# Moving delta, its product with u, and the split of B and C to other engines in a Mamba phase

### What is the reference?

```python
xx, res = jnp.split(x @ in_w.T, 2, axis=-1)
xx = silu(conv1d(xx) + conv_b)                       # u: 512 channels x 256 tokens
delta, B, C = jnp.split(einsum('bdl,kd->blk', xx, xproj_w), [16, 32], axis=-1)
delta = jax.nn.softplus(delta @ dt_w.T + dt_b)
# per state n of 16: h = exp(delta*A[n]) * h + delta*u*B[n];  y += h*C[n]
y = y + u * D[:, None]
out = (y * silu(res)) @ out_w.T
```

### What was edited?

VectorE's five operations that split B and C are gone. ScalarE rounds B and C to bf16 straight from `G` in slot 9; in slots 13 and 14 PE forms the remainder (dbc minus the parts made so far, the minus in the matrix `less`) in `G`, and ScalarE rounds it into the next part. Relu writes into `xx_pad`, which is free by then, the skip product moves from slot 13 to slot 11, softplus moves ahead of `v_neg` in slot 12, and delta and delta\*u go from GpSimd to VectorE.

```diff
             bc3 = [sb(f"bc3{i}", [96, T], BF16) for i in range(2)]
-            bc_mid, bc_rest = sb("bc_mid", [32, T], BF16), sb("bc_rest", [32, T])
+            less = sb("less", [64, 32], BF16)
...
# PE
-                        pe.wait_ge(S("bc"), 4 * ((g + 1) // NS) + 4)
+                        pe.wait_ge(S("bc"), 3 * ((g + 1) // NS) + 3)
...
-                        G.free = S("low"), p + 1
+                        G.free = S("bc"), 3 * p + 1
...
+                    if n in (13, 14) and real(p):
+                        k = n - 13
+                        pe.wait_ge(S("less"), 2)
+                        pe.wait_ge(S("low"), p + 1)
+                        pe.wait_ge(S("bc"), 3 * p + k + 1)
+                        pe.wait_ge(*G.free)
+                        nc.tensor.matmul(G.t[0:32, 0:T], ident[0:32, 0:32], dbc[0:32, :], start=True, stop=False)
+                        nc.tensor.matmul(G.t[0:32, 0:T], less[0:32 * k + 32, :], bc3[p % 2][0:32 * k + 32, :],
+                                         start=False, stop=True).then_inc(S("bc_less"), 1)
+                        G.free = S("bc"), 3 * p + k + 2
...
# VectorE
-                    if n == 10 and real(p):
-                        b3 = bc3[p % 2]
-                        dve.wait_ge(S("low"), p + 1)
-                        nc.vector.tensor_copy(b3[0:32, :], dbc[0:32, :]).then_inc(S("bc"), 1)
-                        dve.wait_ge(S("bc"), 4 * p + 1)
-                        nc.vector.tensor_tensor(bc_rest[:, :], dbc[0:32, :], b3[0:32, :], ALU.subtract).then_inc(S("bc"), 1)
-                        dve.wait_ge(S("bc"), 4 * p + 2)
-                        nc.vector.tensor_copy(bc_mid[:, :], bc_rest[:, :]).then_inc(S("bc_mid"), 1)
-                        dve.wait_ge(S("bc_mid"), p + 1)
-                        nc.vector.tensor_copy(b3[32:64, :], bc_mid[:, :]).then_inc(S("bc"), 1)
-                        nc.vector.tensor_tensor(b3[64:96, :], bc_rest[:, :], bc_mid[:, :], ALU.subtract).then_inc(S("bc"), 1)
+                    if n == 13 and real(p):
+                        dve.wait_ge(S("softplus"), 2 * p + 2)
+                        dve.wait_ge(S("relu"), 4 * p + 4)
+                        nc.vector.tensor_tensor(delta[p % 2][:, :, :], delta[p % 2][:, :, :], xx_pad[:, :, TAPS - 1:], ALU.add).then_inc(S("delta"), 1)
+                        dve.wait_ge(S("delta"), p + 1)
+                        dve.wait_ge(S("skip"), 4 * p + 4)
+                        dve.wait_ge(S("x_proj"), p + 1)
+                        nc.vector.tensor_tensor(u[p % 2][:, :, :], delta[p % 2][:, :, :], u[p % 2][:, :, :], ALU.mult).then_inc(S("du"), 1)
...
# ScalarE
-                    if n == 12 and real(m):
-                        act.wait_ge(S("neg_v"), m + 1)
-                        act.wait_ge(S("attT"), m - 1)
-                        nc.scalar.activation(v_neg[m % 2][:, :, :], halves(G.t[:, :]), ACT.Copy).then_inc(S("v_neg"), 1)
...
-                        act.wait_ge(S("bc"), 4 * p)
+                        act.wait_ge(S("bc_less"), 2 * p)
                         nc.scalar.activation(dbc[:, :], G.t[0:2 * NS + RANK, 0:T], ACT.Copy).then_inc(S("low"), 1)
+                        act.wait_ge(S("spread_c"), NS * (p - 1))
+                        nc.scalar.activation(bc3[p % 2][0:32, :], G.t[0:32, 0:T], ACT.Copy).then_inc(S("bc"), 1)
...
-                            nc.scalar.activation(work[p % 2][:, d, :], x, ACT.Relu, bias=dt_b[:, d:d + 1]).then_inc(S("relu"), 1)
+                            act.wait_ge(S("conv"), 2 * p + 2)
+                            nc.scalar.activation(xx_pad[:, d, TAPS - 1:], x, ACT.Relu, bias=dt_b[:, d:d + 1]).then_inc(S("relu"), 1)
                     if n == 12 and real(p):
...                      # softplus (Exp, Ln) as before
-                    if n == 13 and real(p):
-                        act.wait_ge(S("delta"), p + 1)
+                    if n == 12 and real(m):
+                        act.wait_ge(S("neg_v"), m + 1)
+                        act.wait_ge(S("attT"), m - 1)
+                        nc.scalar.activation(v_neg[m % 2][:, :, :], halves(G.t[:, :]), ACT.Copy).then_inc(S("v_neg"), 1)
+
+                    if n in (13, 14) and real(p):
+                        k = n - 13
+                        act.wait_ge(S("bc_less"), 2 * p + k + 1)
+                        nc.scalar.activation(bc3[p % 2][32 + 32 * k:64 + 32 * k, :], G.t[0:32, 0:T], ACT.Copy).then_inc(S("bc"), 1)
+                    if n == 11 and real(p):
+                        act.wait_ge(S("u_silu"), p + 1)
                         for d in range(DT):
                             nc.scalar.activation(work[p % 2][:, d, :], u[p % 2][:, d, :], ACT.Copy, scale=skip_w[:, d:d + 1]).then_inc(S("skip"), 1)
...
# GpSimd
-                    if n == 13 and real(p):
-                        pool.wait_ge(S("softplus"), 2 * p + 2)
-                        pool.wait_ge(S("relu"), 4 * p + 4)
-                        nc.gpsimd.tensor_tensor(delta[p % 2][:, :, :], delta[p % 2][:, :, :], work[p % 2][:, :, :], ALU.add).then_inc(S("delta"), 1)
-                        pool.wait_ge(S("delta"), p + 1)
-                        pool.wait_ge(S("skip"), 4 * p + 4)
-                        pool.wait_ge(S("x_proj"), p + 1)
-                        nc.gpsimd.tensor_tensor(u[p % 2][:, :, :], delta[p % 2][:, :, :], u[p % 2][:, :, :], ALU.mult).then_inc(S("du"), 1)
```

More of the change, by code:

```diff
@@ L477, in vector_program @@
                 dve.wait_ge(S("const_dma"), 32)
+                for j in range(2):
+                    nc.vector.tensor_scalar(less[32 * j:32 * j + 32, :], ident[32 * j:32 * j + 32, 32 * j:32 * j + 32], -1.0, None,
+                                            ALU.mult).then_inc(S("less"), 1)
                 dve.wait_ge(S("mamba_dma"), 144)
@@ L605, in scalar_program @@
                         act.wait_ge(S("conv"), 2 * p)
+                        act.wait_ge(S("delta"), p)
                         nc.scalar.activation(xx_pad[:, 2 * j:2 * j + 2, TAPS - 1:], halves(ACC.t[:, :]), ACT.Copy).then_inc(S("in_pad"), 1)
@@ L841, in first_phase @@
                     e.wait_ge(S(f"x2_store{i}"), 8 * BATCH)
-            once = ("u_silu gate_silu x_proj low delta du gated out_proj bc_mid x_proj kept_sum neg_v v_neg cols attT "
+            once = ("u_silu gate_silu x_proj low delta du gated out_proj x_proj kept_sum neg_v v_neg cols attT "
                     "o_proj x1_turned x1T q_proj k_proj v_proj v_added")
             retire({name: BATCH for name in set(once.split())})
+            retire({"bc": 3 * BATCH, "bc_less": 2 * BATCH, "less": 2})
             retire({name: STEPS for name in ("spread_c", "multiplied", "summed", "decay", "scanned", "dbu",
                                              "scores1", "scores2", "nmax", "exp1", "probs")})
-            retire({name: 4 * BATCH for name in ("in_proj", "bc", "abs", "relu", "skip", "v_padded", "valued")})
+            retire({name: 4 * BATCH for name in ("in_proj", "abs", "relu", "skip", "v_padded", "valued")})
+            retire({name: BATCH for name in ("biased", "lse_turned", "lseT", "ln_sums", "v_cols", "x2_turned", "x2T", "rstd_a", "rstd_c")})
+            retire({name: 2 * BATCH for name in ("in_pad", "conv", "dt_proj", "res_in", "softplus", "y_taken", "values_lse", "nlse", "masked",
+                                                 "q_biased", "k_biased", "q_part", "k_part", "q_rest", "k_rest")})
+            retire({"ln_a": 8 * BATCH, "ln_c": 8 * BATCH, "conv_out": 4 * BATCH, "negated": 3 * BATCH})
         ROWS = BATCH * TT
```

### What did one profiled run look like?

The page is one execution under the profiler, slowest core; times in us unless marked ns, Lnnn a source line. Parts: engine busy times, 40 slices in busy tenths (PEclk is TensorE's granted clock), DMA queues, the critical chain, the costliest instruction groups (busy, mean ns, idle before and its releaser), DMA issues.

```text
span 3540.7 us, 51112 instructions
## 1 busy us (share of the span) xinstructions
PE 2758.9 (78%) x17814; PEld 1896.2 (54%) x17814; DVE 2388.1 (67%) x3928; ACT 1809.6 (51%) x4193; POOL 1414.2 (40%) x929
## 2 busy tenths in 40 slices
PE   4788898888888888887669935788888888738980
PEld 3345455544445554444348933566666666627980
DVE  3999999989989998998556553445545455523336
ACT  3566666656666665664436452244453444423435
POOL 2565555556555555655103552112122122241006
PEclk8888898989889898898779965899999999869995
DMA  2033331233332223332224344334344443334224
GB/s 76 30 66 63 66 67 44 57 63 66 69 66 64 45 60 63 66 66 51 39 85 129 121 147 134 80 84 101 89 102 99 95 107 73 89 119 129 78 69 139
DMA packets 303743, 288.35 MB, mean 81 GB/s; under 512 B 78244, under 2 KB 274996, under 8 KB 300420
## 3 DMA queue, kind: packets, MB, share of 16 engines
q1 hardware_dynamic: 290534, 249.68, 29.2%
q0 software_dynamic: 12960, 35.41, 3.4%
HBM read 197.70 MB, written 87.29 MB: 80 GB/s over the span
## 4 chain that ended last, share of the span: by engine, by line
PE 48%; DVE 27%; issue 6%; ACT 5%; DMA 3%; POOL 3%; SPq 1%; DVEq 0%; POOLq 0%; ACTq 0%
DVE hs L487 9%; PE bank L337 6%; PE bank L175 3%; PE bank L183 3%; DVE nmaxC L508 3%; DVE hs L498 2%; DVE topX L1866 2%; PE bank L1785 2%; PE bank L2241 2%; PE bank L2243 2%; PE bank L2242 2%; PE bank L1679 1%; DVE probsC L513 1%; PE bank L1660 1%; PE bank L377 1%
## 5 line engine op out<-in xcount | busy, mean ns | idle before, releaser
L712 POOL TENSOR_TENSOR hs<-u,b_all 128x1024 f32<-128x1024 f32 x256 | 607.0, 2371 | 543.9 <-DVE hs L487 339.9
L487 DVE TENSOR_TENSOR_SCAN hs<-dA,hs 128x1024 f32<-128x1024 f32 x256 | 678.1, 2649 | 65.0 <-ACT dA L586 43.8
L337 PE MATMUL bank<-hs,ident 128*128 128x512 f32 x1024 | 577.3, 693 | 2.0 <-DVE hs L498 2.0
L586 ACT ACTIVATE dA<-delta,w_A_log 128x255 f32<-128x255 f32 x1024 | 433.7, 506 | 81.0 <-DVE hs L487 80.7
L595 ACT ACTIVATE bank<-bank,nmaxC 128x256 f32<-128x256 f32 x512 | 228.3, 446 | 333.8 <-DVE nmaxC L508 333.8
L498 DVE TENSOR_TENSOR hs<-hs,bank 128x1024 f32<-128x1024 f32 x256 | 312.5, 1221 | 25.5 <-DVE hs L487 0.5
L337 PEld LDWEIGHTS bank<-hs,ident 128*128 128x128 f32 x1024 | 203.2, 220 | 168.9 <-issue 155.1
L330 PE MATMUL bank<-bc,consts 96*128 96x256 bf16 x256 | 77.1, 302 | 165.6 <-DVE hs L498 165.0
L508 DVE TENSOR_REDUCE nmaxC<-bank 128x2 f32<-128x512 f32 x256 | 165.2, 685 | 52.2 <-PE bank L290 52.1
L513 DVE TENSOR_TENSOR probsC<-bank,keepT 128x512 f32<-128x512 f32 x256 | 164.2, 683 | 31.3 <-PE bank L298 31.0
L1866 DVE TENSOR_REDUCE topX<-bank 128x3 f32<-128x384 f32 x256 | 130.0, 551 | 72.5 <-PE bank L1650 72.3
(11 more groups left out here) (463 smaller groups left out, 7625.1 us busy)
## 6 DMA issues: line engine op xcount, KB each, us to landing
b_all<-scratch_b SPq DMA_DIRECT2D x64, 512.0 KB, 3.8
sorted_y<-y_tile SPq DMA_DIRECT2D x141, 128.0 KB, 1.7
scratch_q<-q_parts SPq DMA_DIRECT2D x96, 128.0 KB, 2.0
q_packed<-scratch_q SPq DMA_DIRECT2D x96, 128.0 KB, 4.7
scratch_q<-k_parts SPq DMA_DIRECT2D x96, 128.0 KB, 7.2
k_packed<-scratch_q SPq DMA_DIRECT2D x96, 128.0 KB, 5.2
x_tile<-sorted_x SPq DMA_DIRECT2D x71, 128.0 KB, 2.0
ctxT<-in_ctxT SPq DMA_DIRECT2D x32, 256.0 KB, 6.4
```

What stands on the lines that cost most here:

```text
L337: i = nc.tensor.matmul(Y[half].t[:, :], ident[:, :], flat(hs[(g - 1) % 3][:, 2 * half:2 * half + 2, :]), start=state == 0, stop=state == N ...
L487: nc.vector.tensor_tensor_scan(flat(h[:, :, :]), flat(dA[g % 2][:, :, :]), flat(h[:, :, :]), 0.0, ALU.mult, ALU.add).then_inc(S("scanned"), 1)
L586: i = nc.scalar.activation(dA[(g + 1) % 2][:, d, 1:], delta[b % 2][:, d, 1:], ACT.Exp, scale=A[:, d, (g + 1) % NS:(g + 1) % NS + 1])
L712: nc.gpsimd.tensor_tensor(hs[(g + 2) % 3][:, :, :], u[b % 2][:, :, :], b_all[:, (g + 2) % 8, :].unsqueeze(1).broadcast_to([P, DT, T]), ALU ...
```

### What were the times without the change?

| | |
|---|---|
| median of 3 runs | 3561.35 us (3538.15 to 3563.61) |
| profiled execution | 3541.97 us, span 3540.7 us |
| granted TensorE clock, mean | 0.873 of full speed |
| busy, share of the span | PE 78%, DVE 67%, ACT 51%, POOL 40% |
| chain that ended last | PE 48%, DVE 27%, issue 6%, ACT 5%, POOL 3% |
| four skip copies, line 689 (ACT) | 1.69 us together |
| GpSimd's delta, line 753, the first time | 2.36 us, at 54.3 us |

### Did it help?

Change in run time: -0.41%.

| | before | after |
|---|---|---|
| median, 20 runs each | 3556.35 us (3538.15 to 3568.09) | 3542.65 us (3530.86 to 3553.58) |
| ratio of the runs, 95% interval | | 0.9959 (0.9949 to 0.9970) |
| profiled execution, span | 3540.7 us | 3537.4 us |
| start of the last scan (state 255) | 1665.7 us | 1642.6 us |
| mean period, batches 4 to 14 | 103.25 us | 102.67 us |

The change makes the kernel 0.4% faster, about 14 us, where 46 to 51 us were forecast. In the two traces the last scan comes 23.1 us earlier: 3.2 us up to the first scan, 14.3 us in the first four periods (377.7 to 363.4 us), 6.3 us in the next eleven (1135.7 to 1129.4 us), less 0.6 us in the last fifteen slots. What follows the last scan took 1875.0 us in the profiled execution of before and 1894.9 us in that of after.

The account below looks back on a forecast made before the run. VectorE was taken to set the scan phase's pace, PE close behind: 8.6 - 2.4 = 6.2 us a period if VectorE alone limited. About half was expected, 3 us a period (45 us) plus some 5 at the start: 3510 us, 3470 to 3545.

Parts of the forecast that it names:

- Slots 10 to 13 get 0.8 to 0.9 us shorter, because the second dt_proj ends on PE when it did: Second dt_proj ends on PE at 518.50 us whatever VectorE does; slot-13 scan starts near 523.5 instead of 524.3 us.
- The split of B and C is worth little of its 4.1 us: VectorE loses the 4.10 us split before the scan at 514.85 us, but its probs still wait for PE's scores.
- Softplus ahead of v_neg removes the 2.49 us wait of the slot-14 scan: Softplus no longer waits 2.87 us for v_neg's product; slot-14 scan comes near 530.7 instead of 531.6 us.
- The 2.05 us collision of the slot-15 scan with GpSimd goes: Slot-15 scan, 4.34 us beside GpSimd's work against 2.29 us elsewhere, loses about 2.05 us.
- Two operations of 1.22 us come on VectorE: Two added 128x1024 products or sums cost VectorE about 2.4 us a period, just fitting in ahead of the slot-14 scan.
- Some 5 us at the start: At the start, where GpSimd's two operations (2.36 and 2.75 us) stand bare, some 5 us are saved.
- About 3 us in each of 15 periods: In the scan phase, the gains together save about 3 us a period, 45 us.
- VectorE idles for only about 4 us in a period: In one scan-phase period of 102.3 us, VectorE sets the pace and idles only about 4 us.
- The way to slower, PE's remainders holding the scores back: Remainders waiting in slots 13 and 14 delay the next scores, say 5 us a period: about 3590 us; slower had 0.04.

### Why was the prediction wrong?

It forecast 3510 us, about 46 to 51 us less; measured were 3542.65 us against 3556.35, a ratio of 0.9959 (0.9949 to 0.9970). The direction was right, the size was not.

The main cause is TensorE's clock. In slot 10 of each period PE idles 2.46 us for VectorE's copy of `lseTC`; within 0.1 to 2 us of the end of this gap the granted clock falls to 0.50 (1.2 GHz) and stays there for 7 to 17 us, though PE is busy all the time. With 20 spare products in that gap and all else the same, the clock held 1.00 through slots 10 to 12, and the changed kernel took 3494.98 us (ratio 0.9816, 0.9785 to 0.9848), 48 us less than the 3542.65 us without them. Slots 10 to 13 took 24.7 us on average in place of 28.8 us. The Trainium skill, page "TensorE: Matmul & The Clock Gate", Part 1, says: "the default state is throttled, and activity releases the throttle". The trace agrees on the direction: the clock fell behind the idle stretch and came back to 1.00 after 7 to 17 us of work.

The kernel before has the same gap, and its clock falls too. But there VectorE's split of B and C stands in slot 10, and VectorE is busy for nearly all of slots 11 and 12 (in one period 4.63 of 4.73 us and 4.62 of 4.72 us). The change takes the split away, and VectorE waits there for PE: it is busy for 5.14 of 8.46 us and 5.33 of 6.59 us in the same period, PE for all of them.

Step by step:

- *Slots 10 to 13 get 0.8 to 0.9 us shorter, because the second dt_proj ends on PE when it did.* This is the step that failed: on average of batches 4 to 14 they got 1.4 us longer (27.4 to 28.8 us). The forecast took PE's durations from one period of the kernel before, in which the low clock lasted 7 us and the second dt_proj ran at full clock in 1.13 us. In the changed kernel that dt_proj ended 13.4 us behind the start of the slot-10 scan, as before, in three of these eleven periods only. In the other eight, with low clock for 13.5 or 17 us, it took 2.07 us and ended at 15.3 us. In one such period VectorE came 4 us earlier and waited 3.20 us for scores that PE made at half clock. In the kernel before the low stretch was longer than 7 us in three of the eleven. The mean period fell by 0.6 us (103.25 to 102.67), not 3.
- *The split of B and C is worth little of its 4.1 us.* That PE stands behind it was right, and it was worth less than nothing: with the split back on VectorE, and the rest of the change in place, the kernel took 3528.23 us (ratio 0.9921, 0.9893 to 0.9950), against 3542.65 us (0.9959, 0.9949 to 0.9970) without it. Slots 10 to 13 then took 26.8 us, 0.6 us less than before, near what was forecast for the whole change.
- *Softplus ahead of v_neg removes the 2.49 us wait of the slot-14 scan.* Right: the idle time before all scans fell from 65.0 to 6.6 us.
- *The 2.05 us collision of the slot-15 scan with GpSimd goes.* Right for that slot: it went from 6.8 to 4.7 us, the scan from 4.34 to 2.28 us. (Beside that scan stood only GpSimd's product for the next state; its work on u had ended 0.3 us before.) What the forecast left out is that collisions come up elsewhere: with PE late, GpSimd's products run into the scans of slots 11 to 13, which take 1.5 us more in a period than before. The 256 scans together took 678.1 us before and 676.6 us after.
- *Two operations of 1.22 us come on VectorE.* The product took 1.23 us. The sum took 1.22 us where GpSimd's product had just ended, and 1.73 to 2.34 us where it ran beside the sum. The Trainium skill, "GPSIMD Engine Reference", Specifications, names contention on the shared SBUF interface for VectorE operations with two SBUF inputs. The trace agrees: 2.06 us beside GpSimd's product, 1.23 us without it.
- *Some 5 us at the start.* Over-sized: the first scan came 3.2 us earlier.
- *About 3 us in each of 15 periods.* The first four gave 14.3 us together, more than that: 4.6 and 4.9 us in the first two, in which PE has no attention work and no wait for `lseTC` yet, then 3.2 and 1.7 us. The next eleven gave 6.3 us where some 33 us were forecast. In the two traces that is nearly the whole miss.
- *VectorE idles for only about 4 us in a period.* It was busy for 93.9 of the 102.3 us of that period, and so idle for 8.4 us. No term of the sum hangs on this.
- *The way to slower, PE's remainders holding the scores back.* They cost something: with the remainder products left out (and B and C three times as large) the ratio was 0.9906 (0.9871 to 0.9940). But slots 14 and 15, where they could hold scores back, took 4.7 us either way; the difference stands in slots 11 to 13, 21.6 us in place of 23.1 us on average. How it comes about there is not shown.

That the direction came out right is in part luck: in the last eleven periods it hangs on the gain in slots 14 and 15, 2.1 us a period, outweighing a loss in slots 10 to 13, 1.4 us, that was not forecast.

What stays open is why the clock stays low for 7 us in one period and 17 us in the next with the same instructions, and why the longer stretches are more frequent with the split gone; they recur in a cycle of about three periods in both kernels.

### What carries over to other kernels?

Before work is taken off one of two engines that run close together, reckon with the other's durations at half clock as well: here a short idle stretch of PE just ahead of the place turned the engine that had slack into the limit, and the freed time was spent waiting for it. Look at several periods, not one: the period that the forecast was read from was of the better kind. Look for the gap, and try to fill it with the change in place: the same filler brought 48 us (1.3%) in the changed kernel and cost 0.8% in the old one, where the gap only moved to a later place, with VectorE's split ahead of it and v_neg and softplus behind it. And where one engine executes in order, a chain to the critical work should not stand behind a product that may come late.

### What did the runs show of the hardware that was not expected?

An idle stretch of 2.46 us of PE, busy before and behind it, was followed by a granted clock of 0.50 for 7, 13.5 or 17 us of unbroken work, in each of 13 periods looked at (batches 2 to 14), in the kernel before and in the one after. With 20 bf16 products of 128x256 in it the clock stayed at 1.00 for the next 17 us. The idle stretches of 0.67 and 0.46 us in slot 9 were followed by no fall. One of 1.63 us in slot 13 of the kernel with the spare products was followed by 0.50 for 3.5 us in seven of eleven periods and by none in the other four.

A scan of 128x1024 took 2.28 us alone, and 4.22 us when GpSimd's product of the same size had begun 0.3 us ahead of it. In the same stretch VectorE's product with C, which reads PSUM, took 1.22 us beside GpSimd's work too.

The part of the kernel behind the last scan took 1875 us in one execution and 1891 to 1899 us in seven others, though no run changed anything in it. That is 16 to 24 us of difference, more than the 14 us that this change brought.
